# A decoder layer whose attention goes from single heads to head pairs, with exponentials written as f16 subnormals and DMA transposes

### What does this kernel compute?

```python
def act_quant(x):
    scale = 127.0 / jnp.clip(jnp.max(jnp.abs(x), axis=-1, keepdims=True), EPS)
    return jnp.clip(jnp.round(x * scale), -128.0, 127.0) / scale      # value of the forward pass
...
xq = act_quant(x)
q, k, v = (act_quant(heads(bit_linear(xq, W))) for W in (Wq, Wk, Wv))
w = act_quant(jax.nn.softmax(q @ k.T / sqrt(D), axis=-1))
y = act_quant(w @ v)
y = act_quant(bit_linear(merge(y), Wp))
...
x = layernorm(x + attention(x))
x = layernorm(x + wkv(x, ctx))
x = layernorm(x + ffn(x))
```

### Which lines change?

Attention runs by pairs of heads, 32 in a batch. The exponential has log(127 x 2^-24) added to its bias and writes f16: 2^-24 is the step of f16 subnormals, so the write itself rounds to the integer weight. One DMA turns a pair's 128x1024 weights from SBUF to SBUF. The same kind of transfer, all from the SP queue, takes the place of the TensorE transposes and the copies behind them for x, q, k, y and x2; only f32 transposes stay on TensorE. q and k of a head are read as 64 partitions each, where q was padded with zeros to 128. The 16 heads of a tile write side by side into one PSUM bank, so no head's output is copied. The maximum takes a pair at once. The loops over tiles and batches are unrolled.

```diff
+NW = 4
+PT = H // 2
+PB = NT * PT
+LAG = 4
+RING = 4
+GRID = 2.0 ** -24
+LOG_GRID = log(QMAX * GRID)
...
+        w_int = wide[:, 0:4, :].bitcast(F16)
+        weightT = sb("weightT", [P, RING, 2 * NT, P], F16)
...
+            def turn_x(b, t):
+                n = b * NT + t
+                sp.wait_ge(x_rounded, n + 1)
+                if n >= 2:
+                    sp.wait_ge(qkv_done, n - 1)
+                sp.dma_start_transpose(xT[:, t % 2], x_int[:, t % 2, :]).then_inc(xT_in[t % 2], 16)
+
+            def turn_qk(b, t):
+                n = b * NT + t
+                here = slice(t * P, (t + 1) * P)
+                sp.wait_ge(q_ready, n + 1)
+                if b:
+                    sp.wait_ge(scores_done, b * PB)
+                sp.dma_start_transpose(qT[:, :, here], q_int[:, t % 2, :]).then_inc(qT_in[t % 2], 16)
+                sp.wait_ge(kv_ready, n + 1)
+                sp.dma_start_transpose(kT[:, :, here], k_pair[:, t % 2].rearrange("p h s d -> p (h s d)")).then_inc(
+                    kT_in[t % 2], 16)
+
+            def turn_weights(b, p):
+                g = b * PB + p
+                sp.wait_ge(exp_done, 2 * g + 2)
+                if g >= RING:
+                    sp.wait_ge(pair_weighed, g - RING + 1)
+                sp.dma_start_transpose(weightT[:, g % RING], w_int[:, g % RING, :]).then_inc(weightT_in[g % RING], 16)
+
+            def turn_y(b, t):
+                n = b * NT + t
+                sp.wait_ge(y_pair_ready, n + 1)
+                if n:
+                    sp.wait_ge(proj_done, n)
+                sp.dma_start_transpose(yT_pair, y_pair).then_inc(yT_in, 16)
+
+            def turn_x2(b, t):
+                n = b * NT + t
+                sp.wait_ge(x2_pair_ready, n + 1)
+                if b:
+                    sp.wait_ge(up_done, b * NI)
+                sp.dma_start_transpose(x2T[:, :, t * P:(t + 1) * P], x2_pair[:, t % 2, :]).then_inc(x2T_in[t % 2], 16)
...
+            turn_x(0, 0)
+            for b in range(B):
+                turn_x(b, 1)
+                turn_x(b, 2)
+                turn_qk(b, 0)
+                turn_x(b, 3)
+                for t in range(1, NT):
+                    turn_qk(b, t)
+                for p in range(PB):
+                    turn_weights(b, p)
+                    if p in (17, 25):
+                        turn_y(b, (p - 17) // PT)
+                turn_y(b, 2)
+                turn_y(b, 3)
...
-            def unit(b, i):
-                k = ring(i)
-                pool.wait_ge(exp_done, number(b, i) + 1)
-
-                if due(turn_number(b, i) - 3):
-                    pool.wait_ge(turned, turn_number(b, i) - 3)
-                apart(pool, pool_passed)
-                g.tensor_scalar(w_int[:, k % 4, :], e_row[:, k % 2, :], QMAX, ROUND16, ALU.mult,
-                                ALU.add).then_inc(weights_rounded, 1)
...
+            def pair_bias(b, p):
+                pool.wait_ge(max_done, b * PB + p + 1)
+                for half in range(2):
+                    at = 2 * p + half
+                    last = g.tensor_scalar(exp_bias[:, p % 4, half:half + 1], neg_max[:, p % 4, half:half + 1],
+                                           sc[:, at:at + 1], LOG_GRID, ALU.mult, ALU.add)
+                last.then_inc(bias_done, 1)
...
+            def exp_pair(b, p):
+                g = b * PB + p
+                act.wait_ge(bias_done, g + 1)
+                if g >= RING:
+                    act.wait_ge(weightT_in[g % RING], ring_landed(g - RING))
+                for half in range(2):
+                    at = 2 * p + half
+                    a.activation(w_int[:, g % RING, half * T:(half + 1) * T], score_bank[:, 2 * (p % 2) + half, :], ACT.Exp,
+                                 bias=exp_bias[:, p % 4, half:half + 1], scale=sc[:, at:at + 1],
+                                 accum_out=e_sum[:, at:at + 1]).then_inc(exp_done, 1)
...
+            def score(b, p):
+                g = b * PB + p
+                t, j = divmod(p, PT)
+                for half in range(2):
+                    if g >= 2:
+                        pe.wait_ge(exp_done, 2 * (g - 2) + half + 1)
+                    at = slice(half * 2 * HD, (half + 1) * 2 * HD)
+                    last = te.matmul(score_bank[:, 2 * (p % 2) + half, :], qT[at, j, t * P:(t + 1) * P], kT[at, j, :],
+                                     start=True, stop=True)
+                last.then_inc(scores_done, 1)
+
+            def weigh(b, p):
+                g = b * PB + p
+                t, j = divmod(p, PT)
+                pe.wait_ge(weightT_in[g % RING], ring_landed(g))
+                if j == 0:
+                    if t >= 2:
+                        pe.wait_ge(y_scaled_done, b * NT + t - 1)
+                    elif b:
+                        pe.wait_ge(x2_summed, b * NT)
+                for half in range(2):
+                    head = 2 * j + half
                     for c in range(NT):
...
+                        for part in range(2):
+                            last = te.matmul(y_bank[:, t % 2, head * HD:(head + 1) * HD], weightT[:, g % RING, half * NT + c, :],
+                                             v_pair[:, c, head, part, :],
+                                             start=(c == 0 and part == 0), stop=(c == NT - 1 and part == 1))
+                last.then_inc(pair_weighed, 1)
...
+                for p in range(PB + LAG):
+                    if p < PB:
+                        score(b, p)
+                    if p >= LAG:
+                        weigh(b, p - LAG)
+                    for t in range(3):
+                        project(b, t, p - t * PT)
...
+            def pair_max(b, p):
+                dve.wait_ge(scores_done, b * PB + p + 1)
+                v.tensor_reduce(neg_max[:, p % 4, :], score_bank[:, 2 * (p % 2):2 * (p % 2) + 2, :], AX.X, ALU.max,
                                 negate=True).then_inc(max_done, 1)
...
-            def unturn(b, i):
-
-                r = ring(i) % 2
-                dve.wait_ge(turned, turn_number(b, i) + 1)
-                v.tensor_scalar(wT_int[:, r, :], turn16[:, r, 0:T], -ROUND16, None, ALU.add).then_inc(turned_copied, 1)
```

More of the change, by code:

```diff
@@ L1 @@
 from contextlib import ExitStack
-from math import sqrt
+from math import log, sqrt
 import concourse.bass as bass
@@ L30, with landed, ring_landed @@
 Q, K, V = 0, 1, 2
[L31 to L44, removed]
+INPUT_SLICES = NT + 2
+def landed(n):
+    return 16 * (n // 2 + 1)
+def ring_landed(g):
+    return 16 * (g // RING + 1)
 def decoder_layer(nc, x, ctxT, wT, decay, bonus, gateT, upT, downT, gate_s, up_s, down_s, out):
@@ L183, in decoder_layer @@
         x_rounded = sem("x_rounded")
-        xT_done = sem("xT_done")
-        xT_copied = sem("xT_copied")
+        xT_in = [sem(f"xT_in{i}") for i in range(2)]
         qkv_done = sem("qkv_done")
@@ L192, in decoder_layer @@
         kv_ready = sem("kv_ready")
[L193 to L196, removed]
+        kT_in = [sem(f"kT_in{i}") for i in range(2)]
+        qT_in = [sem(f"qT_in{i}") for i in range(2)]
         scores_done = sem("scores_done")
@@ L200, in decoder_layer @@
         exp_done = sem("exp_done")
[L201 to L204, removed]
+        weightT_in = [sem(f"weightT_in{i}") for i in range(RING)]
+        pair_weighed = sem("pair_weighed")
         y_scaled_done = sem("y_scaled_done")
@@ L237, in decoder_layer @@
         x2_pair_ready = sem("x2_pair_ready")
-        x2T_done = sem("x2T_done")
-        x2T_copied = sem("x2T_copied")
+        x2T_in = [sem(f"x2T_in{i}") for i in range(2)]
         gate_done = sem("gate_done")
@@ L247, in decoder_layer @@
         down_read = sem("down_read")
+        out_summed = sem("out_summed")
         out_ready = sem("out_ready")
-        w_loaded = [sem(f"w_loaded{i}") for i in range(4)]
+        w_loaded = [sem(f"w_loaded{i}") for i in range(NW)]
         ffn_loaded = [sem(f"ffn_loaded{i}") for i in range(3)]
@@ L302, in _ @@
             sp.dma_start(vT[:], cd[:, 0:NC, :]).then_inc(ctx_loaded, 16)
[L304 to L312, removed]
+            turn_x(0, 0)
[12 more added lines that the diff above has]
+                turn_y(b, 3)
+                if b + 1 < B:
+                    sp.wait_ge(x1_ready, (b + 1) * NT)
+                    sp.dma_start(x_in[:], xd[:, (b + 1) * NT:(b + 2) * NT, :]).then_inc(x_loaded, 16)
+                turn_x2(b, 0)
+                if b + 1 < B:
+                    turn_x(b + 1, 0)
+                for t in range(1, NT):
+                    turn_x2(b, t)
+                if b + 1 < B:
+                    sp.wait_ge(wkvT_done, (b + 1) * NT)
+                    sp.dma_start(vT[:], cd[:, (b + 1) * NC:(b + 2) * NC, :]).then_inc(ctx_loaded, 16)
         @block.gpsimd
@@ L383, in row_bias @@
[L383 to L394, removed]
-                project(b, tile_of(i) - 2, H + ring(i))
@@ L397, in attention, with quantise_qkv @@
-            def attention(b):
-                for i in range(2 * H):
```

(120 more changed lines are left out.)

608 lines of the change are left out of this document (174 added, 434 removed).

### What does the profiler show before the change?

The page is one execution under the profiler, slowest core; times in us unless marked ns, Lnnn a source line. Parts: engine busy times, 40 slices in busy tenths (PEclk is TensorE's granted clock), DMA queues, the critical chain, the costliest instruction groups (busy, mean ns, idle before and its releaser), DMA issues.

```text
span 1035.0 us, 18358 instructions
## 1 busy us (share of the span) xinstructions
PE 647.6 (63%) x5416; PEld 358.9 (35%) x5416; DVE 740.0 (71%) x1451; ACT 560.7 (54%) x1179; POOL 539.8 (52%) x793
## 2 busy tenths in 40 slices
PE   1336777204776777844576776855477777845887
PEld 0113454102334444412233444423133445423333
DVE  6376987796558897696576887598485987698124
ACT  3166886423578776513378876532368876441330
POOL 5243766463457565644255665465156766474231
PEclk9675987656898889976798877976798977976898
DMA  8800000101000000102000000102000000000001
GB/s 231 190 1 1 2 2 0 41 0 41 1 1 2 2 1 1 41 10 75 1 1 1 2 2 1 39 3 72 10 1 1 3 1 1 1 0 21 21 1 41
DMA packets 11927, 22.42 MB, mean 22 GB/s; under 512 B 1088, under 2 KB 2496, under 8 KB 11840
## 3 DMA queue, kind: packets, MB, share of 16 engines
q1 hardware_dynamic: 7056, 12.86, 3.6%
q0 software_dynamic: 2480, 4.33, 2.4%
q10 hardware_dynamic: 2304, 4.20, 1.1%
HBM read 21.51 MB, written 4.19 MB: 25 GB/s over the span
## 4 chain that ended last, share of the span: by engine, by line
DVE 26%; issue 26%; PE 25%; POOL 13%; ACT 8%; DMA 1%; ACTq 1%; DVEq 1%; POOLq 0%; SPq 0%
PE bank L984 8%; DVE neg_max L1134 5%; PE turn_bank L855 4%; DVE wide L1141 4%; PE bank L921 2%; POOL wide L441 2%; PE turn_bank L860 2%; PE bank L998 2%; POOL arena L445 2%; PE score_bank L838 2%; DVE wide L1113 2%; DVE raw_max L1105 1%; POOL arena L451 1%; POOL wide L380 1%; ACT wide L608 1%
## 5 line engine op out<-in xcount | busy, mean ns | idle before, releaser
L608 ACT ACTIVATE wide<-score_bank,exp_bias,sc 128x512 f32<-128x512 f32 x256 | 199.6, 780 | 42.5 <-POOL exp_bias L387 31.2
L380 POOL TENSOR_SCALAR wide<-wide 128x512 f16<-128x512 f32 x256 | 163.0, 637 | 66.4 <-PE turn_bank L860 23.6
L1134 DVE TENSOR_REDUCE neg_max<-score_bank 128x1 f32<-128x512 f32 x256 | 173.1, 680 | 26.5 <-PE score_bank L838 25.7
L855 PE MATMUL turn_bank<-ident,wide 128*128 128x128 f16 x1024 | 121.7, 253 | 87.6 <-ACT rows L616 80.9
L855 PEld LDWEIGHTS turn_bank<-ident,wide 128*128 128x128 f16 x1024 | 76.8, 112 | 172.4 <-ACT rows L616 90.9
L1141 DVE TENSOR_SCALAR wide<-turn_bank 128x512 f16<-128x512 f16 x256 | 106.7, 417 | 33.9 <-PE turn_bank L860 31.8
L998 PE MATMUL bank<-dT,hT 128*128 128x512 f16 x352 | 84.7, 405 | 47.1 <-DVE o_tile L1376 37.2
L984 PE MATMUL bank<-x2T,gT 128*128 128x512 f16 x352 | 91.4, 407 | 10.3 <-ACT arena L668 4.3
L860 PE MATMUL turn_bank<-v_pair,wide 128*128 128x32 f16 x2048 | 96.5, 182 | 0.0
L493 POOL TENSOR_TENSOR hT<-o_tile,hT 128x512 f16<-128x512 f32 x44 | 51.5, 1171 | 78.2 <-ACT hT L727 78.2
L984 PE MATMUL bank<-x2T,uT 128*128 128x512 f16 x352 | 85.2, 386 | 7.1 <-DVE o_tile L1367 7.1
(11 more groups left out here) (163 smaller groups left out, 1449.7 us busy)
## 6 DMA issues: line engine op xcount, KB each, us to landing
x_in<-x SPq DMA_DIRECT2D x4, 1024.0 KB, 5.3
arena<-wT SPq DMA_DIRECT2D x4, 1024.0 KB, 10.8
vT<-ctxT SPq DMA_DIRECT2D x4, 1024.0 KB, 5.3
out<-o_tile ACTq DMA_DIRECT2D x16, 256.0 KB, 2.0
gT<-gateT POOLq DMA_DIRECT2D x1, 1408.0 KB, 10.4
uT<-upT POOLq DMA_DIRECT2D x1, 1408.0 KB, 19.0
dT<-downT POOLq DMA_DIRECT2D x1, 1408.0 KB, 30.2
ds<-down_s SPq DMA_DIRECT2D x1, 256.0 KB, 13.8
```

Of the source, the lines that this page charges most:

```text
L380: g.tensor_scalar(w_int[:, k % 4, :], e_row[:, k % 2, :], QMAX, ROUND16, ALU.mult, ALU.add).then_inc(weights_rounded, 1)
L608: a.activation(e_row[:, k % 2, :], score_bank[:, k % 4, :], ACT.Exp, bias=exp_bias[:, k % 4:k % 4 + 1], scale=sc[:, at], accum_out=e_sum[: ...
L855: last = te.transpose(turn16[:, r, c * P:(c + 1) * P], w_int[:, k % 4, c * P:(c + 1) * P], ident16[:])
L1134: v.tensor_reduce(neg_max[:, k % 4:k % 4 + 1], score_bank[:, k % 4, :], AX.X, ALU.max, negate=True).then_inc(max_done, 1)
```

### How long did it take before?

| | before |
|---|---|
| median of three runs | 1034.83 us |
| span of the profiled execution | 1035.0 us |
| busy share DVE, PE, ACT, POOL | 71%, 63%, 54%, 52% |
| DMA queues' share of 16 engines' span, the two largest | 3.6%, 2.4% |
| GpSimd rounding of a unit's weights (L380) | 163.0 us in 256, 637 ns each |
| TensorE transposes of weights (L855) | 121.7 us in 1024, 253 ns each |
| VectorE copy of turned weights (L1141) | 106.7 us in 256, 417 ns each |
| ScalarE copy of a head's output (L616) | 46.5 us in 256, 182 ns each |

### Faster or slower?

The kernel now needs 5.3% more time.

The changed kernel took 1090.64 us (median of four runs, 1090.08 to 1094.6) against 1035.83 us for the kernel before beside it: a ratio of 1.0534, 95% interval 1.05 to 1.0567. It is slower by 5%, where 990 us was forecast.

The account below looks back on a forecast made before the run. The attention loop, with no engine full, was taken as the bound: 32 pairs in 69 to 74 us against 86, less 2 to 4 us at the ends, saves about 11 us a batch, 45 in all: 990 us, range 940 to 1090.

Parts of the forecast that it names:

- some 86 us for 64 heads, 1.34 us each: Attention before the change, second batch: exponentials run from about 312 to 398 us, taken as the old loop's pace.
- No engine is full there: Old attention loop: per head ScalarE 780 + 195 ns, VectorE 680 + 417, GpSimd 199 + 637; PE waits.
- The loop's length: New attention loop: 4.3 to 4.5 us a turn, two pairs in flight, so 2.15 to 2.3 us a pair.
- its parts: One pair's way in attention: score 0.4, maximum 1.3, two biases 0.4, two exponentials 1.95, hand-overs about 0.4 us.
- Transfers at the ends: Ends of each batch's attention: 2 to 4 us a batch given back as transfer latency.
- The input and closing stages: Stages outside attention: they lose ScalarE copies but gain transfer latency; net put at zero.
- The condition: Attention transfers: all holds if one 256 KB transposing transfer passes in under 2.2 us.
- the rival: Transposing transfers run one behind another at 4 us: attention 128 us a batch, kernel about 1200 us; slower given 0.25.

### Why was the prediction wrong?

**The main cause.** The change passes scores, maxima, biases and exponentials on by pairs of heads, with score banks for two pairs. One turn of that ring is 4.27 us in the trace (score 0.62, maximum 1.24, two biases 0.60, two exponentials 1.52, the rest hand-overs), so a pair takes 2.14 us, while ScalarE needs 1.52 us for it. The kernel before, which handed over by heads, took 2.06 us for two heads with VectorE full. All the work that the change took off VectorE and GpSimd therefore bought nothing in the loop. In a kernel equal to the changed one but for plain copies in place of transposing transfers (1085.5 us), handing over by heads alone brought 1.52 us a pair and 1041.0 us, level with the kernel before (ratio 1.0041). The second cause is the order of TensorE's program: it came to a tile's projection two pairs too early and stood before the transfer of y. With the projection alone moved back by two pairs the kernel with plain copies took 1057.6 us; with both edits 1014.0 us, 2.2% below the kernel before, and attention took 72.2 us a batch, inside the 69 to 74 us that had been forecast for it. How the transposing kernel itself would take these edits was not run.

Of the 100 us between forecast and measurement, attention holds some 74 to 94: 48 to 68 us less were forecast for its four batches, 26 us more were measured. The stretch behind attention holds 17 to 25 (8 to 16 us more forecast, 33 measured); it was not changed by itself.

**The step that failed: "some 86 us for 64 heads, 1.34 us each".** The prediction divided the whole attention of a batch by its heads and took the quotient for the pace of the old ring. The trace had two paces. ScalarE's exponentials in two stretches of 10 us (length, busy time, count with the accumulator reads, clock, DMA share, GB/s) show both, and the rows that the prediction cites are the two ends of the same table:

```profile
320.00:330.00 10.00, 8.37 (x21) 1.00 0.01 2
...
350.00:360.00 10.00, 4.73 (x12) 0.83 0.01 2
```

In the undisturbed stretch two heads took 2.06 us, which would be 66 us for a batch, and the other 19 us lay in the steps where a tile is quantised and projected. The new ring at 2.14 us gives 68.5 us, and it has the same side work to carry, with projections that now wait for a transfer: 91.8 us on average, about 23 us more than the clean pace. The two steps with a projection hold about 11 of these; of the six others, 4.1 to 4.9 us long, at least five a batch stayed at 3.8 us or more in every variant that was run, and none of these aimed at them. A mean with the disturbances in it (2.69 us for two heads) was set against a clean loop without any (2.15 to 2.3 us). Against the clean old pace, the forecast of a gain would have had no ground. "No engine is full there" was wrong for the clean stretch: VectorE was busy for 15.5 of 16 us, and its 680 + 417 ns for a head are close to the clean pace of 1.03 us.

**The loop's length was right, its parts were not.** 2.15 to 2.3 us a pair was forecast and 2.14 us measured. But the two exponentials were put at 1.95 us by adding the accumulator read to them; they start 0.76 us apart, 1.52 us for both. The score, put at 0.4 us, took 0.62 at the low clock, and the two biases, put at 0.4, took 0.60. That these errors cancel is luck. With 1.52 us in hand it would have been plainer that ScalarE waits in this loop, and that the length of the hand-over, not work, sets it.

**Transfers at the ends: 2 to 4 us a batch forecast, mis-sized.** From the last exponential to `wkv` the stretch grew by 33.1 us in four batches, 4.2 us in the first and 9.0 to 10.3 in the others. Two projections lie there one behind the other, each with a transfer and eight matmuls. The chain of the changed kernel:

```profile
431.27 3.09 DMA arena<-arena
434.40 3.60 PE y_bank L774 x8
438.00 4.35 PE bank L820 x16
...
446.85 3.08 DMA arena<-arena
449.97 3.53 PE y_bank L774 x8
```

And that of the kernel before:

```profile
412.25 0.40 PE turn_bank L912 x4
...
416.55 1.73 PE turn_bank L921 x8
```

The last tile's projection took 3.53 us in place of 1.73, and a transfer of 3.08 us stands where 0.40 us of turns and a copy stood. TensorE had stood idle for 2.7 and 4.2 us just before these projections. That the low clock is what lengthens them is shown only for a projection inside attention, which filler matmuls brought from 3.60 to 1.90 us; no run changed this stretch alone.

**The input and closing stages: "I put them at zero".** Attention inputs gained 21.8 us in four batches. The start lost 22.0 us: the first transposing transfer of x lay 27 us behind the loads of weights, where the kernel before turned x on TensorE in 0.62 us. This wait was missing from the sum altogether, and that the two nearly cancel, so that the zero came out, is luck; what the inputs gained by, no run separated. `wkv` and all the rest gained 5.7 us. With plain copies, the first copies of x put ahead of the last loads and the feed-forward loads moved back, the first maximum over the projections began 22 us sooner, but the kernel gained only 9.3 us (1076.2 against 1085.5 us), since a later copy fell behind the moved loads. Advanced Engine Details and Errata, in the Trainium skill, says under X-Bar Transpose (TRN2) that transposing transfers are as fast as regular ones. These runs agree nearly: 3.2 us against 2.9 us for a plain copy in 256-byte pieces, though 2.3 us in pieces of 2 KB.

**The condition and the rival held no danger.** The forecast was to hold if a transposing transfer passed in under 2.2 us, and such transfers in a row at 4 us each were the way to 1200 us. They landed in 3.2 us, so as a landing time the condition failed; but the next was under way before one had landed, and each took 1.23 us of the queue, less than a pair's 2.14. Plain copies in their place changed 1090.6 to 1085.5 us only, and the clean step not at all.

**The clock was not in the prediction.** TensorE lost its turns, and the granted clock in undisturbed attention went from 0.99 to 0.50. With plain copies and two filler matmuls a pair it was 1.00 there again, and a pair took 2.03 us in place of 2.14; the kernel gained 7.7 us (1077.8 us). In three of the four batches the full clock also lasted through the first projection, which took 1.90 us in place of 3.60, and the step around it 5.81 us in place of 7.50. The later projections ran at the low clock again. Were all sixteen on the path and at the full clock, some 27 us would be saved (16 times 1.7), an estimate that no run tested.

### What carries over to other kernels?

Before a loop's mean time is compared with a forecast for a new loop, split it: read the clean step from a stretch without side work, and price the side work in the new loop too. When work is taken off the engine that is full, the next bound can be the length of the ring, and coarser hand-overs lengthen it: count what one turn moves and compare it with what the busiest engine needs. A transfer that takes the place of an engine's own work needs its consumer moved back in the fixed program by as long as it takes to land. Look also at which bulk loads it queues behind, and at what comes to stand behind those loads when they are moved.

### What did the runs show of the hardware?

- The accumulator read of an exponential (0.19 to 0.20 us in the trace) overlaps the exponentials beside it: those of 512 columns start 0.76 us apart, not 0.97.
- A transposing transfer of 128x1024 f16 between places of SBUF lands in 3.2 us; a plain copy of the same bytes in 2.9 us in 256-byte pieces and 2.3 us in 2 KB pieces. The queue spends 1.23 us on issuing each transposing one, 0.59 and 0.47 us on the copies.
- With two filler matmuls a pair the granted clock of the undisturbed stretch went from 0.50 to 1.00; behind the long steps it fell again, to 0.75 and 0.63. A projection of eight 512-column matmuls took 1.90 us at the full clock and 3.60 us at the low one.
- A 128 KB transposing transfer of x issued behind the weight loads landed in 27.0 us; a plain copy of it issued ahead of the last weight load, with the feed-forward loads moved back, landed in 2.37 us.
